# Mamba, feed-forward and expert block on eight cores: small weights packed, first B rows spread by TensorE, side stages laid out anew

## The chip, the cores and the metric

One Trainium2 chip, all eight of its cores. Each core takes one of the eight batch rows and runs the same program on it; the cores exchange nothing. A core has TensorE (PE in the profile), VectorE (DVE), ScalarE (ACT), GpSimd (POOL) and SyncE (SP), which here issues every transfer. The metric is the device time in microseconds of the slowest core.

## What is computed

The input is x with shape (8, 1024, 256). Cut to what matters, the reference is

```python
xn = layernorm(x)
# 1. mamba: d_inner 512, 16 states, convolution of 4 taps
xs, z = split(xn @ in_proj_w.T)
xs = silu(causal_conv(xs, conv_w) + conv_b)
dt_r, Bm, Cm = split(xs @ x_proj_w.T)                # 16 + 16 + 16 columns
dt = softplus(dt_r @ dt_proj_w.T + dt_proj_b)
h[t] = exp(dt * A) * h[t-1] + dt * Bm[t] * xs        # per channel and state
y[t] = sum over states of h[t] * Cm[t]
a = ((y + D * xs) * silu(z)) @ out_proj_w.T
# 2. two layers behind it
h1 = ln1(a + xn)
h2 = ln2(leaky(h1 @ f1 + b) @ f2 + b + h1)
# 3. eight experts, two of them chosen per token
gates = softmax over the top 2 of (cosine(xn, centroids) + xn @ w_route)
moe = sum over experts of gates * (gelu(xn @ w1 + b1) @ w2 + b2)
out = x + h2 + moe
```

## The kernel before

**Tiling.** A core's 1024 tokens are 8 tiles of 128 and are cut into three pieces of 256, 512 and 256 tokens (k = 0, 1, 2). In each piece the recurrence runs over 16 states, and in each state over 4 groups of 128 channels: 3 x 16 x 4 = 192 scans, each one VectorE instruction (`scan`, L905). A state of a piece is called q, from 0 to 47.

**The main loop.** For each scan ScalarE makes exp(dt*A) (`make_dA`, L1118), GpSimd makes the product of dt*xs with the row of B that belongs to the state (`make_bu`, L1381, as a rule one instruction for the four groups of a state), and SyncE fetches that row, spread over all 128 partitions, from a small DRAM copy of B (`spread_b`, L501, into one of the `bbc` buffers). TensorE turns the result of four scans round (`turn`, L588: 4 transposes into a bank `hT`), and VectorE adds the turned state, times C, to y (`add_up`, L918). The main loop of an engine is its function `main`.

**Side stages.** Everything else runs beside that loop: normalising and turning x (L599), in-projection (L606), the taps of the convolution (L957), the projection to dt, B and C (L611, copied to `brows` by L1145), dt (L617, softplus in L1151 to L1161, GpSimd's part in L1442 and L1447), D times xs (`skip`, L625), the turning of C (`turn_c`, L635, copied to `cT` by L999), z (L714), the output projection (L725), the two layers (L742, L750), the experts' two products (`m1` L864, `m2` L885), the routing (L854) and the gates (logits L1515 and L1518, the largest two L1083, their weights L1522 to L1532).

**What sets the order.** Each engine runs its instructions in program order. Where a side stage stands between the scans is set by a table `SLOT` (from L31): a number is the scan before which a piece of work is due. On each engine a function `weave` runs the main loop slot by slot and lets the streams of side work go whose number has come; a number lower than the one before it in its stream means that the piece follows directly. What all engines do ahead of the first scan stands in functions called `fill` (and `begin` on ScalarE), and slots below zero order that part.

**The start.** SyncE's `fill` issues 16 loads one by one: x of the first piece, the identity, half of in_proj (`win_s`), `wconv`, `bconv`, then `d_s`, `wx_s`, `wdt_s`, `nega` (A_log), centroids, routing weights, `mb1`, the rest of x, the other half of in_proj and `m1`. TensorE waits for `win_s`, `wconv` and `bconv` together (`s_win`, 3 x 16) before the in-projection. Once ScalarE has copied dt_r, B and C of the first 256 tokens to `brows`, SyncE stores B to DRAM and reads the rows of the first states back into `bbc`. The ten loads of the later weights (`rest`) are placed by `SLOT` as well.

## Time and profile before

| | |
|---|---|
| time, median of 3 runs | 358.01 us (357.45 to 358.66) |
| profiled execution, its own time | 360.2 us |
| span of its slowest core (core 5) | 358.4 us |
| spans of cores 0 to 7 | 356.6, 357.6, 350.9, 349.3, 356.4, 358.4, 349.0, 345.3 us |
| core 5 busy: PE, DVE, ACT, POOL | 293.8, 288.3, 203.5, 226.6 us |

The span goes from the first to the last instruction of a core; 1.8 us of the profiled execution's own time lie around it, and that execution took 2.2 us more than the median. Times in the rows are microseconds from the start of the span. The granted clock is a share of TensorE's full speed (2.4 GHz); 0.50 is its lower level, 1.2 GHz, and a mean over a stretch lies between.

### The profile page before, as it was taken

How to read it: one execution, taken by the hardware profiler on the slowest of the kernel's cores; microseconds unless marked ns; L12 is line 12 of the kernel's file. 1: busy time of each engine (PE TensorE's matmuls, PEld its weight loads, DVE VectorE, ACT ScalarE, POOL GpSimd, SP SyncE). 2: the span in 40 equal slices, each digit the busy share in tenths (PEclk: the TensorE clock that was granted, in tenths of full speed). 3: DMA queues.
4: the chain of work that ended last, by engine and by line, in shares of the span. 5: the costliest groups of instructions: out<-in, count | busy, mean ns of one | idle time of the engine just before them, and what ended most of it. 6: DMA issues, size and time to landing. Idle time of an engine off the chain costs nothing.

```text
span 358.4 us, 4004 instructions; the slowest of 8 cores (345.3 to 358.4 us)
## 1 busy us (share of the span) xinstructions
PE 293.8 (82%) x1254; PEld 204.6 (57%) x1254; DVE 288.3 (80%) x458; ACT 203.5 (57%) x367; POOL 226.6 (63%) x195
## 2 busy tenths in 40 slices
PE   4859899988969959989989788856589499998775
PEld 3644354443545647867877644433367376787564
DVE  2574996866876688699899989999996899998623
ACT  1486658888698344258774435647744465544121
POOL 3238543059976769488296959676889785553311
PEclk9998886877877765888877979985569789999899
DMA  6915682010014650000311102101562110000100
GB/s 144 231 51 132 143 236 75 30 35 0 15 42 109 117 88 30 29 2 0 91 45 44 30 31 47 41 32 59 100 78 65 53 60 30 0 2 0 59 2 29
DMA packets 15765, 21.56 MB, mean 60 GB/s; under 512 B 2616, under 2 KB 10336, under 8 KB 15488
## 3 DMA queue, kind: packets, MB, share of 16 engines
q1 hardware_dynamic: 15744, 21.31, 24.1%
q8 instruction: 10, 0.16, 0.2%
q14 instruction: 11, 0.09, 0.1%
HBM read 20.16 MB, written 1.15 MB: 59 GB/s over the span
## 4 chain that ended last, share of the span: by engine, by line
PE 40%; DVE 25%; ACT 16%; issue 10%; POOL 5%; DMA 2%; SPq 1%; DVEq 0%; POOLq 0%; ACTq 0%
DVE hrows L905 14%; DVE y L918 8%; PE hT L588 6%; PE side_ps L714 5%; PE moe_ps L864 4%; PE side_ps L725 4%; PE pre_ps L606 3%; POOL bu L1381 3%; PE moe_ps L885 3%; PE side_ps L742 2%; ACT dA L1118 2%; DMA bconv_s<-in_bconv 2%; ACT hid L1364 2%; POOL hid L1539 1%; PE side_ps L720 1%
## 5 line engine op out<-in xcount | busy, mean ns | idle before, releaser
L1381 POOL TENSOR_TENSOR bu<-xs,bbc 128x1024 f32<-128x1024 f32 (+2 forms) x66 | 151.1, 2297 | 31.4 <-DVE hrows L905 23.8
L1118 ACT ACTIVATE dA<-dt,nega 128x256 f32<-128x256 f32 (+1 forms) x180 | 92.6, 544 | 59.8 <-DVE hrows L905 59.4
L905 DVE TENSOR_TENSOR_SCAN hrows<-dA,carry,bu 128x256 f32<-128x256 f32 (+1 forms) x124 | 120.7, 993 | 0.8 <-POOL bu L1381 0.8
L588 PE MATMUL hT<-ident,hrows 128*128 128x128 f32 x512 | 93.6, 327 | 29.3 <-DVE y L918 14.5
L918 DVE SCALAR_TENSOR_TENSOR y<-hT,cT,y 128x512 f32<-128x512 f32 x128 | 93.3, 730 | 23.0 <-PE hT L588 22.9
L588 PEld LDWEIGHTS hT<-ident,hrows 128*128 128x128 f32 x512 | 72.4, 167 | 63.3 <-DVE hrows L905 25.2
L905 DVE TENSOR_TENSOR_SCAN hrows<-dA,bu 128x256 f32<-128x256 f32 x56 | 36.1, 676 | 13.2 <-ACT dA L1118 10.7
L864 PE MATMUL moe_ps<-xnT,m_s 128*128 128x512 f32 x64 | 36.8, 704 | 3.5 <-ACT hid L1352 2.3
L885 PE MATMUL moe_ps<-m_s,hid 128*128 128x256 f32 x128 | 33.6, 413 | 0.0
L885 PEld LDWEIGHTS moe_ps<-m_s,hid 128*128 128x128 f32 x128 | 26.4, 210 | 4.1
L1539 POOL TENSOR_TENSOR hid<-hid,grow 128x512 f32<-128x512 f32 x16 | 21.0, 1327 | 11.5 <-DMA grow<-g_rows 10.5
L864 PEld LDWEIGHTS moe_ps<-xnT,m_s 128*128 128x128 f32 x64 | 12.8, 221 | 15.9 <-issue 10.8
L714 PE MATMUL side_ps<-win_s,xnT 128*128 128x512 f32 x32 | 20.9, 791 | 0.3 <-ACT gz L1278 0.2
L1352 ACT ACTIVATE hid<-moe_ps,mb_s 128x512 f32<-128x512 f32 x16 | 10.9, 681 | 13.9 <-PE moe_ps L864 13.9
L606 PE MATMUL pre_ps<-xnT,win_s 128*128 128x256 f32 (+1 forms) x28 | 12.3, 593 | 4.3 <-DMA bconv_s<-in_bconv 1.9
L1389 POOL COPY carry<-hrows 128x4 f32<-128x4 f32 x32 | 6.2, 193 | 14.5 <-DVE hrows L905 14.5
L725 PE MATMUL side_ps<-wout_s,yT 128*128 128x256 f32 x48 | 13.8, 439 | 1.4 <-ACT yT L1271 1.4
L1489 POOL TENSOR_TENSOR post_rs<-post_ve,mhalf 128x1 f32<-128x1 f32 x4 | 2.2, 554 | 18.2 <-DVE post_ve L1038 18.2
L742 PE MATMUL side_ps<-h1T,f_s 128*128 128x256 f32 (+1 forms) x32 | 12.3, 521 | 0.8 <-ACT h1T L1301 0.4
L957 DVE SCALAR_TENSOR_TENSOR pre_ps<-xpad,wconv_s,pre_ps 128x256 f32<-128x256 f32 (+1 forms) x14 | 7.9, 563 | 5.9 <-ACT pre_ps L1142 5.6
L750 PE MATMUL side_ps<-f_s,yT 128*128 128x256 f32 x48 | 12.1, 399 | 0.0
L725 PEld LDWEIGHTS side_ps<-wout_s,yT 128*128 128x128 f32 x48 | 10.1, 221 | 3.5 <-ACT yT L1271 2.1
(213 smaller groups left out, 384.8 us busy)
## 6 DMA issues: line engine op xcount, KB each, us to landing
bbc<-b_rows SPq DMA_DIRECT2D x31, 256.0 KB, 3.8
grow<-g_rows SPq DMA_DIRECT2D x16, 256.0 KB, 3.8
m_s<-in_m SPq DMA_DIRECT2D x2, 1024.0 KB, 11.7
win_s<-in_win SPq DMA_DIRECT2D x2, 512.0 KB, 7.7
f_s<-in_f SPq DMA_DIRECT2D x2, 512.0 KB, 13.1
...
```

The source lines that it names most:

```text
L588: t = pe.transpose(hT[i % NHT][:, g * P:(g + 1) * P], hrows[:, (q * G + g) % (GROUPS * G), at:at + P], ident[:, :])
L606: t = pe.matmul(bank[:, i * W[k]:(i + 1) * W[k]], win_s[:, kk, g * P:(g + 1) * P], xnT[:, kk, tokens(k)], start=(kk == 0), stop=(kk == K - 1))
L714: t = pe.matmul(side_ps[:, :], xnT[:, kk, j * P:(j + 1) * P], win_s[:, kk, DI:2 * DI], start=(kk == 0), stop=(kk == K - 1))
L725: pe.matmul(bank[:, n * DM:(n + 1) * DM], yT[:, g, j % J * P:(j % J + 1) * P], wout_s[:, g, :], start=(g == 0), stop=False)
L742: t = pe.matmul(bank[:, i * W[k]:(i + 1) * W[k]], f1_s[:, kk, m * P:(m + 1) * P], h1T[:, kk, h_held(k)], start=(kk == 0), stop=(kk == K - 1))
L864: t = pe.matmul(moe_ps[:, :], m1_s[:, ex, kk, :], xnT[:, kk, m * T:(m + 1) * T], start=(kk == 0), stop=(kk == K - 1))
L885: t = pe.matmul(bank, hid[:, ex, n * P:(n + 1) * P], m2_s[:, ex, :], start=False, stop=(ex == E - 1))
L905: dve.tensor_tensor_scan(hrows[:, s % (GROUPS * G), 0:W[k]], dA_tile(s), bu_tile(i)[:, r, :], carry[:, n, g:g + 1] if k else 0.0, ALU.mult ...
L918: dve.scalar_tensor_tensor(out=y[:, j % RING, :], in0=hT[i % NHT][:, :], scalar=cT[:, j, n:n + 1], in1=y[:, j % RING, :], op0=ALU.mult, op ...
L1118: act.activation(dA_tile(s), dt[:, g, held(k)], ACT.Exp, scale=nega[:, g, n:n + 1]).then_inc(s_dA, 1)
L1381: pool.tensor_tensor(bu_tile(i), xs[:, blk, held(k)], b_row(q).unsqueeze(1).to_broadcast([P, n, W[k]]), ALU.mult).then_inc(s_bu, 1)
L1539: pool.tensor_tensor(hid[:, ex, :], hid[:, ex, :], grow[i % 2][:, :], ALU.mult).then_inc(s_mg, 1)
```

## The change

1. Ten small weights (conv weights and bias, the projection to dt/B/C, A_log, D, `mb1`, `fb1`, ln1, `fb2`) are laid side by side on the host and come in one transfer of 128 x 298 numbers, `small`. SyncE's `fill` issues 11 loads instead of 16, `rest` 7 instead of 10. `wdt` and `mb2` come with 65 rows instead of 128. TensorE waits for `win_s` alone before the in-projection.
2. The B rows of the states q = 0 and q = 1, 2 aren't fetched from DRAM: three products of `brows` with a column of the identity (`lay_b`) spread them over the partitions in PSUM, and VectorE copies them to `bbc` (two copies, 128x256 and 128x512).
3. The DRAM copy of B is kept piece by piece, so that a load of two rows reads one run of 2 KB instead of two of 1 KB.
4. ScalarE makes exp(dt*A) of the first two scans ahead of the third softplus.
5. All numbers of `SLOT` are others.

```diff
 SLOT = {
...
-    "pool_soft": ((30.98, 40.49), (96.43,)),
-    "dve_cT": ((48.11,), (95.98,)),
+    "pool_soft": ((36.13, -70.45), (115.87,)),
+    "dve_cT": ((52.84,), (132.47,)),
...
-    "dve_top": ((27.52,), (103.6,)),
+    "dve_top": ((13.65,), (102.44,)),
...
-        b_dram = nc.dram_tensor("b_rows", [DS, L], F32).ap()
+        b_dram = [nc.dram_tensor(f"b_rows{k}", [DS, W[k]], F32).ap() for k in range(NP)]
...
+        WIDTHS = (G * DC, G, G * XW, G * DS, G, E, F, 2 * K, K)
+        small = sb("small", [P, sum(WIDTHS)])
+        def columns(i):
+            return small[:, sum(WIDTHS[:i]):sum(WIDTHS[:i + 1])]
+        wconv_s = columns(0).rearrange("p (g c) -> p g c", g=G)
+        bconv_s = columns(1)
...
+        lay_bank = (dA[2], moe_ps)
...
-        N_WIN, N_WFIRST, N_WREST, N_WMOE = 3 * 16, 7 * 16, 9 * 16, 16
+        N_WFIRST, N_WREST, N_WMOE = 3 * 16, 6 * 16, 16
...
+        LOCAL = 2
+        def loaded(q):
+            i = LOAD_OF[q]
+            if i < LOCAL:
+                return s_bps, i + 1
+            return s_bbc[i % NBB], 16 * (i // NBB + 1 - (i % NBB < LOCAL))
...
-                for dst, src in ((win_s[:, :, 0:DI], win[:, :, 0:DI]), (wconv_s[:, :, :], wconv), (bconv_s[:, :], bconv)):
-                    eng.dma_start(dst, src).then_inc(s_win, 16)
-                for dst, src in ((d_s[:, :], dvec), (wx_s[:, :, :], wx), (wdt_s[:, :], wdt), (nega[:, :, :], alog), (cent_s, cent),
-                                 (wrc_s[:, :, 0:E], wroute), (mb1_s[:, :], mb1)):
+                eng.dma_start(win_s[:, :, 0:DI], win[:, :, 0:DI]).then_inc(s_win, 16)
+                eng.dma_start(small[:, :], packed).then_inc(s_packed, 16)
+                for dst, src in ((wdt_s[0:ONES + 1, :], wdt), (cent_s, cent), (wrc_s[:, :, 0:E], wroute)):
                     eng.dma_start(dst, src).then_inc(s_wfirst, 16)
...
-                for i in range(NBB):
+                for i in range(LOCAL, NBB):
                     spread_b(i)
...
+            def lay_b(i):
+                for at, q in enumerate(LOADS[i]):
+                    t = pe.matmul(lay_bank[i][:, at * W[0]:(at + 1) * W[0]], ident[0:XW, DTR + q:DTR + q + 1].to_broadcast([XW, P]),
+                                  brows[0:XW, 0:W[0]], start=True, stop=True)
+                t.then_inc(s_bmm, 1)
...
-                w.wait_ge(s_win, N_WIN)
+                w.wait_ge(s_win, 16)
                 for g in range(G):
                     project_in(0, (g,), in_bank[g])
...
                 for i, gs in enumerate(SOFT[0]):
                     project_dt(0, gs, dt_bank[i])
+                    if i < LOCAL:
+                        lay_b(i)
...
                 for i, gs in enumerate(SOFT[0]):
                     blk = blocks(gs)
+                    if i < LOCAL:
+                        n = len(LOADS[i]) * W[0]
+                        w.wait_ge(s_bmm, i + 1)
+                        dve.tensor_copy(bbc[i][:, 0:n], lay_bank[i][:, 0:n]).then_inc(s_bps, 1)
...
-            made = [0]
+            made = [2]
...
                 for i, gs in enumerate(SOFT[0]):
+                    if i == len(SOFT[0]) - 1:
+                        for s in range(2):
+                            make_dA(s)
                     w.wait_ge(s_dtmm, i + 1)
                     soft(i, gs, 0, halves(dt_bank[i], W[0])[:, 0:len(gs), :])
```

Three places show the new order; line numbers are those of the kernel named. ScalarE, from the last step of the second softplus to the first exp(dt*A) of the loop, before:

```order
L1161 ACTIVATE sp<-sp 128x256
L1151 ACTIVATE sp<-dA 128x512
L1159 ACTIVATE sp<-sp 128x512
L1161 ACTIVATE sp<-sp 128x512
L1195 ACTIVATE y<-hT 128x512 x2
L1197 ACTIVATE cT<-moe_ps 128x32
L1198 ACTIVATE gz,css<-h 8x256
L1206 ACTIVATE xnT<-pre_ps 128x512
L1206 ACTIVATE xnT<-moe_ps 128x512
L1118 ACTIVATE dA<-dt,nega 128x256 x5
```

and the same place after (`nega` is now a part of `small`):

```order
L1194 ACTIVATE sp<-sp 128x256
L1151 ACTIVATE dA<-dt,small 128x256 x2
L1184 ACTIVATE sp<-dA 128x512
L1192 ACTIVATE sp<-sp 128x512
L1194 ACTIVATE sp<-sp 128x512
L1231 ACTIVATE y<-hT 128x512 x2
L1233 ACTIVATE cT<-moe_ps 128x32
L1234 ACTIVATE gz,css<-h 8x256
L1242 ACTIVATE xnT<-pre_ps 128x512
L1242 ACTIVATE xnT<-moe_ps 128x512
L1314 ACTIVATE gz<-side_ps 128x512
L1151 ACTIVATE dA<-dt,small 128x256 x3
```

Two exps stand ahead of the third softplus; the others stand behind one copy of z more than before.

GpSimd, from its last work on the conv padding to the products of the first state (`css` is the scale of the centroids, which VectorE needs for an instruction that stands ahead of its first scan), before:

```order
L1436 COPY xpad<-xpad 128x4x3
L1496 TENSOR_SCALAR css<-css 8x1
L1498 TENSOR_TENSOR css<-css,mhalf 8x1
L1503 TENSOR_TENSOR gq<-pre_mv,pre_rs 128x4
L1505 TENSOR_TENSOR gss<-gq,pre_rs 128x4
L1507 TENSOR_SCALAR gss<-gss 128x4
L1509 TENSOR_TENSOR ginv<-gss,mhalf 128x4
L1381 TENSOR_TENSOR bu<-xs,bbc 128x256 x2
L1381 TENSOR_TENSOR bu<-xs,bbc 128x512
```

after:

```order
L1471 COPY xpad<-xpad 128x4x3
L1417 TENSOR_TENSOR bu<-xs,bbc 128x256 x2
L1417 TENSOR_TENSOR bu<-xs,bbc 128x512
L1531 TENSOR_SCALAR css<-css 8x1
L1533 TENSOR_TENSOR css<-css,mhalf 8x1
L1538 TENSOR_TENSOR gq<-pre_mv,pre_rs 128x4
L1540 TENSOR_TENSOR gss<-gq,pre_rs 128x4
L1542 TENSOR_SCALAR gss<-gss 128x4
L1544 TENSOR_TENSOR ginv<-gss,mhalf 128x4
```

The products of the first state now stand ahead of the scale and of the gates' norms.

TensorE in the second half of piece 1, where z of the first tiles and the in-projection of piece 2 stand between turns (a turn is 4 transposes `hT<-ident,hrows`, half a state here), before:

```order
L588 MATMUL hT<-ident,hrows 128x128 x8
L714 MATMUL side_ps<-win_s,xnT 128x512 x2
L588 MATMUL hT<-ident,hrows 128x128 x4
L714 MATMUL side_ps<-win_s,xnT 128x512 x2
L606 MATMUL pre_ps<-xnT,win_s 128x256 x4
L588 MATMUL hT<-ident,hrows 128x128 x4
L714 MATMUL side_ps<-win_s,xnT 128x512 x2
L760 MATMUL side_ps<-fb_col,f_s 128x1 x8
L588 MATMUL hT<-ident,hrows 128x128 x4
L606 MATMUL pre_ps<-xnT,win_s 128x256 x4
```

after:

```order
L604 MATMUL hT<-ident,hrows 128x128 x8
L622 MATMUL pre_ps<-xnT,win_s 128x256 x4
L741 MATMUL side_ps<-win_s,xnT 128x512 x2
L604 MATMUL hT<-ident,hrows 128x128 x8
L741 MATMUL side_ps<-win_s,xnT 128x512 x4
L604 MATMUL hT<-ident,hrows 128x128 x8
L622 MATMUL pre_ps<-xnT,win_s 128x256 x4
L787 MATMUL side_ps<-small,f_s 128x1 x8
```

The blocks stand in pairs with two turns between the pairs, where single and double blocks had one turn between them.

## Rows read from the trace of the kernel before

**Rows 1.** The page's chain that ended last, by engine:
```profile
PE 40%; DVE 25%; ACT 16%; issue 10%; POOL 5%; DMA 2%; SPq 1%; DVEq 0%; POOLq 0%; ACTq 0%
```
**Rows 2.** Spans and mean granted clock of two cores:
```profile
core 0: 356.6 us, clock 0.827
...
core 5: 358.4 us, clock 0.822
```
**Rows 3.** Waits of core 5's DVE: waiting, releaser, us, times, longest:
```profile
DVE y L918 <- PE hT L588: 22.9, 16, 3.6
DVE hrows L905 <- ACT dA L1118: 10.7, 7, 4.2
```
**Rows 4.** Timeline, PE, in-projection of core 5: start, us, operation, [idle, releaser]:
```profile
9.48 2.04 PE L606 MATMUL pre_ps<-xnT,win_s 128*128 128x256 f32 x4 [1.92 <-DMA bconv_s<-in_bconv]
```
**Rows 5.** The same on core 0:
```profile
8.13 2.08 PE L606 MATMUL pre_ps<-xnT,win_s 128*128 128x256 f32 x4 [0.52 <-DVE xnT L966]
```
**Rows 6.** Timeline of core 5, DVE up to the first scans:
```profile
7.60 0.42 DVE L966 COPY xnT<-dA 128x256 f32<-128x256 f32 x1 [1.21 <-PE dA L599]
...
25.15 0.69 DVE L978 SCALAR_TENSOR_TENSOR dt<-dA,sp 128x512 f32<-128x512 f32 x1 [0.43 <-ACT sp L1161]
...
27.68 0.34 DVE L1069 TENSOR_SCALAR h<-h,css 8x256 f32<-8x256 f32 x1 [0.46 <-POOL css L1498]
32.24 2.43 DVE L905 TENSOR_TENSOR_SCAN hrows<-dA,bu 128x256 f32<-128x256 f32 x4 [4.22 <-ACT dA L1118]
```
**Rows 7.** Timeline of core 5, ACT from the second softplus on:
```profile
22.89 0.42 ACT L1161 ACTIVATE sp<-sp 128x256 f32<-128x256 f32 x1
...
30.84 0.60 ACT L1206 ACTIVATE xnT<-moe_ps 128x512 f32<-128x512 f32 x1 [3.25 <-PE moe_ps L599]
31.34 2.06 ACT L1118 ACTIVATE dA<-dt,nega 128x256 f32<-128x256 f32 x5
```
**Rows 8.** Timeline of core 5, POOL ahead of the first scan:
```profile
27.08 0.56 POOL L1498 TENSOR_TENSOR css<-css,mhalf 8x1 f32<-8x1 f32 x1
...
29.52 2.64 POOL L1381 TENSOR_TENSOR bu<-xs,bbc 128x256 f32<-128x256 f32 x3
```
**Rows 9.** Timeline of core 5, PE: dt, z ahead of a turn of x, z later:
```profile
21.07 1.03 PE L617 MATMUL dA<-brows,wdt_s 128*128 128x256 f32 x4
...
26.79 3.58 PE L714 MATMUL side_ps<-win_s,xnT 128*128 128x512 f32 x4
...
105.12 3.48 PE L714 MATMUL side_ps<-win_s,xnT 128*128 128x512 f32 x4
109.88 2.39 PE L714 MATMUL side_ps<-win_s,xnT 128*128 128x512 f32 x4
```
**Rows 10.** Timeline of core 5, DVE, the idle stretches spoken of, 50 to 130 us:
```profile
56.63 0.75 DVE L918 SCALAR_TENSOR_TENSOR y<-hT,cT,y 128x512 f32<-128x512 f32 x1 [3.37 <-PE hT L588]
...
74.48 1.27 DVE L905 TENSOR_TENSOR_SCAN hrows<-dA,bu 128x256 f32<-128x256 f32 x2 [2.51 <-POOL bu L1381]
...
85.30 0.69 DVE L905 TENSOR_TENSOR_SCAN hrows<-dA,bu 128x256 f32<-128x256 f32 x1 [2.51 <-ACT dA L1118]
...
101.85 0.23 DVE L999 COPY cT<-pre_ps 128x64 f32<-128x64 f32 x1 [2.03 <-PE pre_ps L635]
...
118.01 0.75 DVE L918 SCALAR_TENSOR_TENSOR y<-hT,cT,y 128x512 f32<-128x512 f32 x1 [2.50 <-PE hT L588]
```
**Rows 11.** Timeline of core 5, POOL, gates and dt in piece 0:
```profile
71.82 0.25 POOL L1522 TENSOR_TENSOR gex<-gl,gtop 128x32 f32<-128x32 f32 x1 [8.33 <-DVE gtop L1083]
...
80.56 2.35 POOL L1442 TENSOR_TENSOR dt<-dt,sp 128x1024 f32<-128x1024 f32 x1 [3.60 <-ACT sp L1156]
82.86 2.34 POOL L1381 TENSOR_TENSOR bu<-xs,bbc 128x1024 f32<-128x1024 f32 x1
```
**Rows 12.** Stretches of core 5: us, busy PE, PEld, DVE, ACT, POOL (x), PEclk, DMA, GB/s:
```profile
100.00:120.00 20.00, 16.92 (x57) 9.17 (x55) 13.51 (x23) 16.97 (x27) 14.52 (x13) 0.76 0.30 88
...
240.00:260.00 20.00, 11.80 (x44) 7.86 (x44) 20.00 (x23) 13.76 (x18) 15.54 (x10) 0.50 0.34 72
```

More of the change, by code:

```diff
@@ L131, in build_block @@
     G = DI // P
-    DC = wconv.shape[2]
-    DS = alog.shape[2]
-    XW = wx.shape[2]
+    DC, DS, XW = sizes
     DTR = XW - 2 * DS
@@ L666, in fill @@
                     skip(0, j, skip_bank0[n])
+                w.wait_ge(s_bps, LOCAL)
                 turn_c(0, moe_ps)
```

196 lines of the change are left out of this document (96 added, 100 removed).

## The prediction, made before the changed kernel ran

> **What bounds the kernel now.** The spans come first: core 5 ends last, core 0 about 2 us before it [rows 2], so a change has to help cores of both kinds. The chain that ended last is shared: TensorE holds 40% of it, VectorE 25%, ScalarE 16% [rows 1]. No single engine is the bound; the places where one waits for another are. So next come VectorE's waits, since it does the scans and the sums and everything in the loop ends there: 22.9 us for turned states, in 16 waits of at most 3.6, and 10.7 us for exp(dt*A), in 7 of at most 4.2 [rows 3]. The reader is to see that these are many waits of 1 to 4 us, each at a place where a side stage stands ahead of what the loop needs. A table that moves side stages can take such a wait away only where the engine it waits for has slack; where TensorE is full, it moves the wait. Last comes the timeline, of which three regions matter: the start (to 32 us, no scan runs), piece 0 (to about 105 us), and the last third of piece 1 (to about 130 us).
>
> **The start.** On core 5 the in-projection begins at 9.48 us, 1.92 us after TensorE was free, and what ended the wait was the load of the conv bias [rows 4], the fifth one issued. On core 0 the same step begins at 8.13 and waited for VectorE's copy of xnT, not for a load [rows 5]. The packed load takes the bias out of that wait. Core 5's copy of xnT ends at 7.60 + 0.42 = 8.02 [rows 6], so the step can begin at about 8.05: 1.4 us earlier on core 5, nothing on core 0. If `win_s` itself should land late, it is less. `small` is needed only behind the first block, 2.04 us later.
>
> From there on everything moves by 1.4, and then the order is new. The second softplus ended at 22.89 + 0.42 = 23.31 [rows 7] and now ends at 21.9. VectorE has two copies more; 0.42 for 128x256 (the copy of xnT), up to 0.69 for 128x512 (the operation on dt of that size) [rows 6]. Copy, dt, product, copy, dt make 0.42 + 0.42 + 0.42 + 0.69 + 0.42 = 2.4, so dt of the second channel group is there at about 24.0, and its exp, 2.06 / 5 = 0.41 [rows 7], at 24.5. The third softplus stands behind that exp. It took from 23.3 to 25.1 (dt of groups 2 and 3 began when it ended [rows 6]), 1.85, and ends at 26.4. Two operations of 0.69 give 27.8, GpSimd's last product of the first state, half of 2.64 [rows 8], 29.1. Now the scale of the centroids, which stands behind these products: two operations, about 0.9 in all (the second 0.56), 30.0; VectorE's scaling with it, 0.34 [rows 6], 30.4. Then the first scan, before at 32.24 behind exps that began at 31.34, held up by a turn of x behind a z block of 3.58 us [rows 7, 9]. So **-1.7 us** on core 5, rounded down for the gaps between steps. The ends: 0 if the chain over the scale takes as long as the old one, -3.1 if it is not late at all. The three spreading products on TensorE are hidden: a product of this shape takes at most 2.04 / 4 = 0.51 [rows 4], the third dt projection was done at 22.1 [rows 9], and ScalarE came to it at 23.3; uncovered they would cost 1.5. On cores of core 0's kind the start gains about 0.3 only, but these cores are 1.8 us shorter.
>
> **Loads.** The reads of B rows in one run, and the later weights behind them, I put at 0: in the loop no load is among VectorE's waits (the two largest stand in [rows 3]; the one that names a load is for the first x). Ends: -0.5 and 0.5.
>
> **Gates (piece 0).** `dve_top` moves from slot 27.52 to 13.65. Before, GpSimd stood 8.33 us for VectorE's largest two with the next product behind them [rows 11], and VectorE then waited 2.51 us for that product [rows 10]. With the largest two 14 scans earlier GpSimd does not stand there. Late next is ScalarE, which makes exps close to need all through piece 0; I take **-1.5** of the 2.51. Ends 0 and -2.5. The expert blocks 0 and 1 now stand as a pair ahead of a turn; the wait of 3.37 at 56.63 [rows 10] stays there, by up to 2.4 (one more block, [rows 9]) longer or, with more turns ahead of it, shorter: 0, ends -2 and 2.4.
>
> **dt (piece 0).** GpSimd stood 3.60 us for the softplus with dt's sum, 2.35 us, and the next product, 2.34, behind it; that product ended at 85.2 [rows 11], just when the scan that waited 2.51 us began [rows 10]. `pool_soft` goes from 30.98 to 36.13, behind one product more. The exp that the row names came at the same time, so part stays: **-1.5**, ends 0 and -2.5. The later halves come as three operations in a row, 3 x 2.35 = 7 us, between two products; a state lasts about 4 us on VectorE (four scans and two sums), and three product buffers hold two states of lead, 8 us. Covered, and up to 3 us if the lead is one state only.
>
> **C of piece 1.** VectorE waited 2.03 us for the turn of C in front of a scan [rows 10]. The copy `cT` goes from slot 48.11 to 52.84, the turn stays. **-1.5**, ends 0 and -2.0.
>
> **z and the in-projection of piece 2.** In 100 to 120 us VectorE is busy 13.51 of 20 and TensorE 16.92 [rows 12]; the longest single wait is 2.50, at a double block [rows 10]. Seven blocks of about 2.4 us [rows 9] now stand in pairs over eight turns instead of singly over six. Two more turns bring VectorE about 2 us of work each beside the same TensorE work (two scans 1.27, a sum 0.75, [rows 10]): up to -4.0. But a pair holds a turn back by twice 2.4, and each of three pairs can cost what the one cost: up to +5. I take **-1.0**, nearest to the row of the double block.
>
> **C and y of piece 2** move to slots 127 to 132, the very boundary of the piece, where before they had thirty scans to spare. The wait is of the kind of the 2.03 row: **+0.7**, ends 0 and 2.0. Expert products, output projection and the tail stand where they stood, within two turns: 0.
>
> **Sum:** -1.7 - 1.5 - 1.5 - 1.5 - 1.0 + 0.7 = -6.5 on core 5; 360.2 - 6.5 = 353.7 for the profiled execution, and since that stood 2.2 above the median of 358.0, 351.5. Core 0 gives 356.6 - 5.1 = 351.5 of span against 358.4 - 6.5 = 351.9, the same.
>
> **The rivals.**
> *Waits only move.* ScalarE and TensorE are close to full in piece 0 and late piece 1, and what one wait frees the next takes: only the start and half of the gates and dt are left, -1.7 - 1.5 + 0.7 = -2.5, 355.5. For it speaks that the 2.51 at 85.30 is put down to an exp [rows 10].
> *More goes.* VectorE's two large kinds of waits, 33.6 us together [rows 3], are loop waits but for the 4.22 of the first scan [rows 6]; if a third of the remaining 29 goes, -10, and -1.7: 346.3. Against it: the work of the full engines is the same.
> *Slower, by the clock.* In late piece 1 a z block took 3.48 us at one time and 2.39 five us later [rows 9]: this is TensorE at a lower granted clock. Where it was busy 11.80 of 20 us the clock was 0.50, where 16.92 it was 0.76 [rows 12]. Spread over eight turns with waits between them, the blocks could fall to the lower clock: 7 x (3.48 - 2.39) = 7.6 on top of the forecast, 359.1 or more. It decides once the clock in 105 to 130 us falls to 0.50 for all of it. The Trainium skill (TensorE: Matmul & The Clock Gate, section What's actually happening) says that the throttled clock is the default and activity releases it; the rows just named agree, and by that rule laying blocks apart is what costs here.
> *The spread rows bring nothing*: the first scan still waits, for the scale of the centroids, until 32.2. Then 353.2.
>
> **How the numbers follow.** A difference under 0.3%, 1.1 us, can't be told from none. Forecast, 0.40, 349 to 354, all faster. Waits only move, 0.22, 354 to 357.5: 0.17 faster, 0.04 same, 0.01 slower. More goes, 0.12, 342 to 349: faster. Spread rows bring nothing, 0.06: faster. Clock, 0.20, 357 to 362: 0.06 same, 0.14 slower. Faster 0.75, same 0.10, slower 0.15. From 345 to 359 half of the second and half of the clock's case lie outside (0.06 and 0.10), so that is the range.
>
> **What would show it.** In-projection on core 5 at 8.1 us; first scan at 30.4, behind the scaling of the centroids; no wait of GpSimd for the largest two over 1 us; no wait of VectorE over 1.5 us for a product or an exp in 55 to 95 us; the copy `cT` without a wait; the waits around the pairs of z blocks at 4 us or less in all; a wait of some 0.7 at the start of piece 2. It is wrong where the start gains less than 1 us on core 5, where the pairs cost VectorE more than 7 us, or where the granted clock in that stretch is near 0.50.

## The result, and the profile after

The changed kernel takes **343.5 us** (342.2 to 343.7, 4 runs) against 358.34 us (357.45 to 358.89, 4 runs) of the kernel before beside it: a ratio of 0.9584 [0.9545, 0.9623]. The prediction of 351.5 had the direction; the gain is 14.8 us where it said 6.5, and the time lies below the range.

The page's chain by engine, to be read beside [rows 1]: TensorE's share went from 40% to 55%, VectorE's from 25% to 16%.

```profile
PE 55%; DVE 16%; issue 9%; POOL 8%; ACT 8%; DMA 3%; DVEq 0%; SPq 0%; POOLq 0%; ACTq 0%
```

Spans and granted clocks of cores 2 and 5 ([rows 2]):

```profile
core 2: 341.9 us, clock 0.842
...
core 5: 336.4 us, clock 0.914
```

In both kernels some cores run an execution at a lower mean clock, and which ones changes from run to run, so I compare stages over the cores with a mean clock of at least 0.868 in the profiled execution, a ratio leaves the executions out that this made long, and a time below without a ratio is too scattered to decide anything. The table has, for them, the mean time from one scan to another (scan 0 is the first; piece 1 begins at 64, piece 2 at 128), and the mean span, each good to 0.1 us; e1, e2 and e13 come below.

| | to scan 0 | 0–4 | 4–16 | 16–52 | 52–76 | 76–128 | 128–144 | 144–191 | rest | span |
|---|---|---|---|---|---|---|---|---|---|---|
| before | 30.7 | 4.2 | 22.8 | 43.4 | 46.6 | 100.8 | 24.7 | 49.7 | 25.7 | 348.6 |
| after | 30.8 | 7.9 | 21.2 | 37.7 | 41.3 | 99.6 | 21.6 | 49.1 | 25.9 | 335.1 |
| difference | 0.1 | 3.7 | -1.6 | -5.7 | -5.3 | -1.2 | -3.1 | -0.6 | 0.2 | -13.5 |
| e1 | 31.3 | 6.7 | 22.7 | 44.2 | 46.1 | 100.7 | 25.7 | 50.0 | 25.8 | 353.2 |
| e2 | 29.9 | 7.0 | 21.0 | 38.0 | 42.0 | 99.3 | 22.6 | 49.0 | 26.0 | 334.8 |
| e13 | 28.9 | 7.0 | 21.3 | 37.6 | 41.3 | 99.8 | 21.4 | 49.1 | 26.0 | 332.4 |

So the start lost 2 us up to scan 16, and three stretches gained 14. In these three the gain is VectorE's idle time: on the same cores it stood idle 9.1 us from scan 16 to 52 before and 1.8 to 3.7 after, 7.1 to 7.8 and 1.3 to 1.9 from 52 to 76, 4.6 to 7.1 and 1.5 to 2.2 from 128 to 144. VectorE's waits on core 5 ([rows 3]: 22.9 and 10.7 us before):

```profile
DVE y L945 <- PE hT L604: 9.7, 11, 5.6
...
DVE hrows L932 <- ACT dA L1151: 1.8, 5, 0.6
```

Of the 33.6 us, 11.5 are left, and one wait of 5.6 is half of that. Core 5 had the lower mean clock before; core 6 of the kernel before, at the higher one, had 25.7:

```profile
DVE y L918 <- PE hT L588: 16.5, 10, 4.2
DVE hrows L905 <- ACT dA L1118: 9.2, 6, 4.2
```

VectorE's timeline on core 5 of after shows where they stand (between 60.39 and 131.82 no other idle stretch is over 0.7 us):

```profile
26.14 0.69 DVE L1009 SCALAR_TENSOR_TENSOR dt<-dA,sp 128x512 f32<-128x512 f32 x1 [1.93 <-ACT sp L1194]
...
30.03 0.34 DVE L1100 TENSOR_SCALAR h<-h,css 8x256 f32<-8x256 f32 x1 [0.87 <-POOL css L1533]
30.30 1.25 DVE L932 TENSOR_TENSOR_SCAN hrows<-dA,bu 128x256 f32<-128x256 f32 x2
...
34.32 1.55 DVE L984 SCALAR_TENSOR_TENSOR pre_ps<-xpad,small,pre_ps 128x512 f32<-128x512 f32 x2 [0.94 <-ACT pre_ps L1175]
...
60.39 0.75 DVE L945 SCALAR_TENSOR_TENSOR y<-hT,cT,y 128x512 f32<-128x512 f32 x1 [5.63 <-PE hT L604]
...
100.34 0.75 DVE L945 SCALAR_TENSOR_TENSOR y<-hT,cT,y 128x512 f32<-128x512 f32 x1 [0.53 <-PE hT L604]
105.77 0.69 DVE L932 TENSOR_TENSOR_SCAN hrows<-dA,bu 128x256 f32<-128x256 f32 x1 [0.47 <-ACT dA L1151]
131.82 0.75 DVE L945 SCALAR_TENSOR_TENSOR y<-hT,cT,y 128x512 f32<-128x512 f32 x1 [0.27 <-PE hT L604]
```

TensorE's timeline on core 5, the in-projection of piece 0 ([rows 4]), the first dt product, the spreading products, z and the in-projection of piece 1, then late piece 1 ([rows 9]; L787 is the fold, 8 products of one column for the layers' bias, which the trace shows as 16):

```profile
8.03 2.08 PE L622 MATMUL pre_ps<-xnT,win_s 128*128 128x256 f32 x4 [0.52 <-DVE xnT L993]
...
18.89 0.70 PE L633 MATMUL side_ps<-brows,wdt_s 65*128 65x256 f32 x2 [0.70 <-ACT brows L1178]
19.52 0.69 PE L657 MATMUL dA<-brows,ident 48*128 48x256 f32 x2
...
20.78 1.13 PE L657 MATMUL moe_ps<-brows,ident 48*128 48x256 f32 x4
...
25.36 3.78 PE L741 MATMUL side_ps<-win_s,xnT 128*128 128x512 f32 x4
...
30.88 1.98 PE L622 MATMUL pre_ps<-xnT,win_s 128*128 128x512 f32 x4 [0.74 <-ACT xnT L1242]
...
105.42 1.99 PE L622 MATMUL pre_ps<-xnT,win_s 128*128 128x256 f32 x8 [0.80 <-ACT xnT L1242]
107.49 1.98 PE L741 MATMUL side_ps<-win_s,xnT 128*128 128x512 f32 x4
...
110.70 1.98 PE L741 MATMUL side_ps<-win_s,xnT 128*128 128x512 f32 x4 [0.36 <-ACT gz L1314]
...
116.12 1.89 PE L622 MATMUL pre_ps<-xnT,win_s 128*128 128x256 f32 x8
118.14 1.92 PE L787 MATMUL side_ps<-small,f_s 128*128 128x1 f32 x16
```

Every block of late piece 1 shown takes 1.9 to 2.0 us; the first z block, ahead of them, takes 1.88 us here but 1.88 to 3.56 over the cores (3.13 to 3.48 before). In the kernel before the second in-projection block stood behind the fold and a turn, and took 3.1 to 3.7 us on every core; on core 6:

```profile
112.62 1.89 PE L606 MATMUL pre_ps<-xnT,win_s 128*128 128x256 f32 x8
...
117.44 1.92 PE L760 MATMUL side_ps<-fb_col,f_s 128*128 128x1 f32 x16 [0.78 <-ACT gz L1278]
...
119.80 3.68 PE L606 MATMUL pre_ps<-xnT,win_s 128*128 128x256 f32 x8
```

GpSimd's wait for the largest two on core 5 of after ([rows 11]: 8.33):

```profile
53.43 0.25 POOL L1557 TENSOR_TENSOR gex<-gl,gtop 128x32 f32<-128x32 f32 x1 [1.46 <-DVE gtop L1114]
```

Stretches of core 5 ([rows 12]; us, busy PE, PEld, DVE, ACT, POOL, PEclk, DMA share, GB/s):

```profile
22.00:30.00 8.00, 8.00 (x26) 4.98 (x26) 5.13 (x10) 4.58 (x12) 4.18 (x8) 0.57 0.18 35
100.00:120.00 20.00, 17.09 (x79) 10.58 (x77) 19.01 (x27) 15.13 (x24) 16.98 (x14) 1.00 0.55 119
```

In 100 to 120 us VectorE is busy 19.0 of 20 us, and the granted clock is 1.00, that is 2.4 GHz. Core 5 had 13.5 and 0.76 before, but at the lower mean clock; the fair row of before is core 6's:

```profile
100.00:120.00 20.00, 16.41 (x69) 10.06 (x70) 16.49 (x29) 15.35 (x24) 16.34 (x14) 0.91 0.31 100
```

Over all cores of the table the clock of this stretch was 0.84 to 0.91 before and 0.93 to 1.00 after. The kernel before also has a long wait behind it, on core 6 the longest one between scans 52 and 76, where core 5 of after has none over 0.6 us:

```profile
139.86 0.75 DVE L918 SCALAR_TENSOR_TENSOR y<-hT,cT,y 128x512 f32<-128x512 f32 x1 [2.32 <-PE hT L588]
```

### The profile page after: what moved, and what is told of

Read it like the earlier page. It is cut to its first block, busy times and chain, and to the rows that moved or that the text cites. A ratio compares the mean times of both kernels' runs of the same rounds, so it can differ in the third digit from the quotient of the medians.

```text
span 341.9 us, 4010 instructions; the slowest of 8 cores (332.8 to 341.9 us)
## 1 busy us (share of the span) xinstructions
PE 287.4 (84%) x1260; PEld 199.8 (58%) x1260; DVE 292.7 (86%) x460; ACT 202.6 (59%) x367; POOL 227.3 (66%) x195
## 4 chain that ended last, share of the span: by engine, by line
PE 55%; DVE 16%; issue 9%; POOL 8%; ACT 8%; DMA 3%; DVEq 0%; SPq 0%; POOLq 0%; ACTq 0%
PE hT L604 11%; DVE hrows L932 9%; PE moe_ps L912 7%; PE moe_ps L891 5%; DVE y L945 5%; PE side_ps L741 4%; POOL bu L1417 4%; PE side_ps L769 3%; PE side_ps L752 2%; PE pre_ps L622 2%; PE side_ps L777 2%; PE pre_ps L627 2%; POOL hid L1574 2%; DMA grow<-g_rows 2%; PE side_ps L747 1%
## 5 line engine op out<-in xcount | busy, mean ns | idle before, releaser
L1151 ACT ACTIVATE dA<-dt,small 128x256 f32<-128x256 f32 (+1 forms) x180 | 91.8, 540 | 48.0 <-DVE hrows L932 46.6
L604 PE MATMUL hT<-ident,hrows 128*128 128x128 f32 x512 | 88.1, 313 | 25.0 <-DVE y L945 19.8
L604 PEld LDWEIGHTS hT<-ident,hrows 128*128 128x128 f32 x512 | 67.9, 159 | 55.2 <-DVE y L945 25.6
L891 PE MATMUL moe_ps<-xnT,m_s 128*128 128x512 f32 x64 | 37.4, 715 | 0.8 <-ACT hid L1388 0.8
L912 PE MATMUL moe_ps<-m_s,hid 128*128 128x256 f32 x128 | 32.4, 401 | 0.0
L1574 POOL TENSOR_TENSOR hid<-hid,grow 128x512 f32<-128x512 f32 x16 | 21.8, 1370 | 7.8 <-DMA grow<-g_rows 7.5
L1425 POOL COPY carry<-hrows 128x4 f32<-128x4 f32 x32 | 6.0, 187 | 22.7 <-DVE hrows L932 22.7
L1388 ACT ACTIVATE hid<-moe_ps,small 128x512 f32<-128x512 f32 x16 | 10.9, 680 | 11.2 <-PE moe_ps L891 11.0
L741 PEld LDWEIGHTS side_ps<-win_s,xnT 128*128 128x128 f32 x32 | 7.4, 248 | 10.5 <-issue 6.6
L752 PE MATMUL side_ps<-wout_s,yT 128*128 128x256 f32 x48 | 12.4, 405 | 0.2 <-ACT yT L1307 0.2
L622 PE MATMUL pre_ps<-xnT,win_s 128*128 128x256 f32 (+1 forms) x28 | 10.5, 515 | 1.2 <-ACT xnT L1242 0.7
L984 DVE SCALAR_TENSOR_TENSOR pre_ps<-xpad,small,pre_ps 128x256 f32<-128x256 f32 (+1 forms) x14 | 7.9, 561 | 3.9 <-ACT pre_ps L1175 3.6
```

What stands on the lines that cost most here:

```text
L604: t = pe.transpose(hT[i % NHT][:, g * P:(g + 1) * P], hrows[:, (q * G + g) % (GROUPS * G), at:at + P], ident[:, :])
L741: t = pe.matmul(side_ps[:, :], xnT[:, kk, j * P:(j + 1) * P], win_s[:, kk, DI:2 * DI], start=(kk == 0), stop=(kk == K - 1))
L752: pe.matmul(bank[:, n * DM:(n + 1) * DM], yT[:, g, j % J * P:(j % J + 1) * P], wout_s[:, g, :], start=(g == 0), stop=False)
L891: t = pe.matmul(moe_ps[:, :], m1_s[:, ex, kk, :], xnT[:, kk, m * T:(m + 1) * T], start=(kk == 0), stop=(kk == K - 1))
L912: t = pe.matmul(bank, hid[:, ex, n * P:(n + 1) * P], m2_s[:, ex, :], start=False, stop=(ex == E - 1))
L1151: act.activation(dA_tile(s), dt[:, g, held(k)], ACT.Exp, scale=nega[:, g, n:n + 1]).then_inc(s_dA, 1)
```

## The experiments

Each changes either the kernel before or the changed one ("after"). Scan times and spans are means over the same kind of cores as in the table.

**Code and table apart.** First all code of the change with the old numbers of `SLOT`, then the old code with the new numbers; only the later loads (`sp_rest`) keep what fits their count.

```diff
 SLOT = {
...
-    "dve_cT": ((52.84,), (132.47,)),
+    "dve_cT": ((48.11,), (95.98,)),
...
```

> The changed kernel with the old numbers of SLOT in every row (only the row for the later weights keeps its new numbers, since it has seven entries): packed weights, spread B rows, reads in one run and the two early exps alone. Theory A (the table): these edits only move the start, by 1.4 to 2 us, so 355.5 to 357 us. Rival B (the code): the loads and the start bring most of the gain, so 346 to 350 us.

361.87 us, ratio 1.0072 [0.9998, 1.0147].

```diff
 SLOT = {
...
-    "dve_cT": ((48.11,), (95.98,)),
+    "dve_cT": ((52.84,), (132.47,)),
...
```

> The kernel before with the new numbers of SLOT (its ten later weights keep their old places): the table alone. Theory A: 345 to 347 us, 2 us or so above the changed kernel's 343.5. Rival B: 352 to 356 us.

342.16 us, ratio 0.9509 [0.9458, 0.9561]. All of the gain is the new numbers'. In the stage table above, the code alone is even late by 3.1 us at scan 4 and never catches up.

**Late piece 1 in the old order.** z of the last four tiles, the in-projection of piece 2 and its taps as before, in the changed kernel:

```diff
-    "pe_in": ((-33.53, -34.45, -0.18, 6.14), (59.61, 66.52)),
+    "pe_in": ((-33.53, -34.45, -0.18, 6.14), (59.52, 63.95)),
-    "pe_z": ((-27.13, -8.97, 6.99, -0.12, 54.83, 59.73, 62.54, 38.06),),
+    "pe_z": ((-27.13, -8.97, 6.99, -0.12, 52.01, 56.01, 58.52, 60.51),),
...
```

> The changed kernel, with z of tiles 4 to 7 and the in-projection, its copies and the taps of piece 2 at the old numbers of SLOT (late piece 1). Theory A says that this region alone, scans 52 to 76, gives 5 to 7 us: 348.5 to 350.5 us, with idle stretches of VectorE of 0.5 to 2.5 us back at scans 56 to 74. Rival C (the region gained only because TensorE came to it without a backlog from piece 0): 343.5 to 345 us, no idle stretch over 1 us there.

348.8 us (344.96 to 355.04), ratio 0.9635 [0.9588, 0.9682]. Scans 52 to 76 take 47.3 us instead of 41.3. TensorE and VectorE on core 5:

```profile
117.53 3.29 PE L622 MATMUL pre_ps<-xnT,win_s 128*128 128x256 f32 x8 [2.70 <-DVE xs L984]
```

```profile
112.72 0.75 DVE L945 SCALAR_TENSOR_TENSOR y<-hT,cT,y 128x512 f32<-128x512 f32 x1 [2.46 <-PE hT L604]
```

The second block of the in-projection needs the bank `pre_ps` and waits until VectorE's taps have emptied it: the two blocks stand so close that the first one's taps aren't done. Behind the 2.70 us of idleness the block takes 3.29 us where it took 1.89. In after four turns and three z blocks lie between the two, here two turns and one block; before, the fold stood there too (its new place is kept here) and filled that time.

**Only z in single blocks**, in-projection behind the third:

```diff
-    "pe_z": ((-27.13, -8.97, 6.99, -0.12, 54.83, 59.73, 62.54, 38.06),),
+    "pe_z": ((-27.13, -8.97, 6.99, -0.12, 52.01, 56.01, 58.52, 60.51),),
-    "act_z": ((-6.65, 2.36, 4.79, -5.57, 55.51, 59.53, 62.17, 64.52),),
+    "act_z": ((-6.65, 2.36, 4.79, -5.57, 51.51, 56.46, 58.99, 62.47),),
```

> The changed kernel, with z of tiles 4 to 7 alone at the old numbers: singles with a turn between, the in-projection of piece 2 behind the third of them instead of behind the first. The prediction said that pairs cost more than singles: then 342 us or less, 1 us below the changed kernel. Theory D (what counts is that the first in-projection comes early, so that its taps free the bank before the second one is due, and TensorE neither waits nor loses its clock): 2 to 3 us above it, with a wait of VectorE of 2 to 2.5 us at the double block of z and in-projection, near scan 62, and none at the output projection, near scan 72, where e3 had 2.7.

350.17 us, ratio 0.9779 [0.9701, 0.9857]; 45.0 us from 52 to 76. Both in-projection blocks take 1.89 us, and VectorE waits at the blocks (core 5). The last z block waits 2.19 us for its bank on all four cores; it then takes 1.98 us on three of them and 3.60 on core 5, while the stretch is about as long on all (44.3 to 45.9 us, 44.7 on core 4, where no block of it is slow). So this loss needs no slow block:

```profile
103.62 0.69 DVE L932 TENSOR_TENSOR_SCAN hrows<-dA,bu 128x256 f32<-128x256 f32 x1 [1.10 <-ACT dA L1151]
...
110.13 0.75 DVE L945 SCALAR_TENSOR_TENSOR y<-hT,cT,y 128x512 f32<-128x512 f32 x1 [2.18 <-PE hT L604]
```

```profile
112.28 3.60 PE L741 MATMUL side_ps<-win_s,xnT 128*128 128x512 f32 x4 [2.19 <-ACT gz L1314]
```

**Only the in-projection of piece 2 ahead of z**, in the kernel before:

```diff
-    "pe_in": ((-15, -2.97, 6, 6.02), (59.52, 63.95)),
+    "pe_in": ((-15, -2.97, 6, 6.02), (55.5, 66.52)),
...
```

> The kernel before with one thing moved in late piece 1: the in-projection of piece 2 stands behind the first z block instead of behind the third, its second half two turns later than before, with the new places of its copies and taps; z blocks stay singles, and all else of SLOT is old. Theory D (an early first in-projection frees its bank in time, so TensorE neither waits for the taps nor falls to its lower clock at the output projection): scans 52 to 76 take 4 to 5 us less than in the kernel before (46.6 on undisturbed cores), 353.5 to 355 us. The prediction's view (the same blocks, so the gain is 1 us or comes from pairs over more turns): 357 us.

355.69 us (352.65 to 366.94) against 360.05, too scattered for a ratio; 44.1 us from 52 to 76 against 46.6 (two cores).

**Both, in the kernel before**, without the fold and with it:

```diff
-    "pe_in": ((-15, -2.97, 6, 6.02), (59.52, 63.95)),
+    "pe_in": ((-15, -2.97, 6, 6.02), (59.61, 66.52)),
-    "pe_z": ((-1, 6.01, 6.03, 11.08, 52.01, 56.01, 58.52, 60.51),),
+    "pe_z": ((-1, 6.01, 6.03, 11.08, 54.83, 59.73, 62.54, 38.06),),
...
```

> The kernel before with the new places of z of tiles 4 to 7 and of the in-projection, copies and taps of piece 2, and nothing else. Theory D: scans 52 to 76 take 41.5 to 42.5 us instead of 47.4 (mean of eight cores), 353 us. Rival C (only with piece 0 laid out anew, since TensorE comes to the region behind the scans): 44 to 45 us there, 355.5 us.

356.95 us, ratio 0.9976 [0.9901, 1.005]: nothing that can be told from none. The scans from 52 to 64 go faster than in after (15.9 us against 17.2), and then comes one wait. TensorE and VectorE on core 4:

```profile
115.75 3.54 PE L760 MATMUL side_ps<-fb_col,f_s 128*128 128x1 f32 x16 [3.17 <-ACT gz L1278]
119.16 1.95 PE L588 MATMUL hT<-ident,hrows 128*128 128x128 f32 x8
120.90 3.62 PE L606 MATMUL pre_ps<-xnT,win_s 128*128 128x256 f32 x8
```

```profile
120.29 0.75 DVE L918 SCALAR_TENSOR_TENSOR y<-hT,cT,y 128x512 f32<-128x512 f32 x1 [4.75 <-PE hT L588]
```

The fold's products stand between the last z pair and the turns, wait for the bank of z, and hold the turns back; the in-projection block behind them takes 3.62 us. With the fold at its new place as well:

```diff
-    "pe_fold": ((51.89,),),
-    "dve_fold": ((65.96,),),
+    "pe_fold": ((67.15,),),
+    "dve_fold": ((67.39,),),
```

> e14 with the folding of fb2 (L760, 2 us on TensorE) at its new place too, behind the second in-projection instead of behind the pair of z blocks; all else as in the kernel before. Theory D: the wait of 4.75 us behind the z pair goes to 2 or less, scans 52 to 76 take 41.5 to 43 us, 353 us in all. Rival C (TensorE comes to the region behind the scans unless piece 0 is laid out anew): 44 us or more, 355.5 us or more.

354.51 us, ratio 0.9879 [0.9735, 1.0024], by the time still not to be told from none; 43.0 us from 52 to 76, 3.6 of the 5.3 us: 41.5 to 42.0 on cores 0, 1 and 4, as in after, and 44.0 to 44.4 on the other three. The fold now stands behind the block; on the same core 4 VectorE has no wait over 0.6 us from scan 52 to 72, and the block is fast:

```profile
116.31 1.89 PE L606 MATMUL pre_ps<-xnT,win_s 128*128 128x256 f32 x8
118.34 1.92 PE L760 MATMUL side_ps<-fb_col,f_s 128*128 128x1 f32 x16
```

**Piece 0 of the table alone**, in the kernel before, and then with late piece 1:

```diff
-    "dve_top": ((27.52,), (103.6,)),
+    "dve_top": ((13.65,), (103.6,)),
...
```

> The kernel before with the new numbers of SLOT for all that prepares piece 1 and for the gates and first products of the first four tiles (scans 0 to 52 or so), the old ones elsewhere. The prediction's terms for gates, dt and C sum to -4.5: 353.5 us. If more goes there, as the trace of the changed kernel says (scan 52 comes 5.9 us earlier on an undisturbed core): 352 us. If the gain there is eaten by late piece 1: 356 to 358 us.

357.08 us (350.52 to 359.38) against 358.18, no ratio. But scan 52 comes at 95.5 instead of 101.1; then the old late piece 1 takes 48.8 us instead of 46.6.

> The kernel before with the new places of all that e7 and e17 move: piece 0's preparation and gates, and late piece 1's z, in-projection, taps and folding. Later stages stand at their old places. If the two add, e7's -2.9 of span and e17's; by the trace of the changed kernel scan 76 comes 10 to 12 us earlier than in the kernel before: 347 to 348 us. Whatever is then left to the changed kernel's 343.5 belongs to the stages behind scan 76.

350.99 us (342.72 to 359.43) against 359.44, no ratio; scan 52 at 94.3, and 42.6 us from there to 76. With both parts scan 128 is at 237.5, as in after (238.5). Mean span 337.1.

**The second output projection.** The stages around the output of piece 1 (512 tokens, due in scans 128 to 144) as before, in after, and the reverse, the new numbers alone in the kernel before:

```diff
-    "pe_turn_y": ((69.62, 43.77), (131.65, 124.43, 139.69, 119.28)),
-    "pe_out": ((70.84,), (134.65, 143.66)),
+    "pe_turn_y": ((69.62, 43.77), (131.01, 132.04, 136.97, 138.54)),
+    "pe_out": ((70.84,), (122.96, 130.41)),
...
```

> The changed kernel, with the turning of y and the output projection of piece 2's first half (four tiles, scans 132 to 142) at the old numbers. Theory A: the longest wait there goes from 0.5 to 1.9 us back to 3.5, so 2 to 3 us slower, 345.5 to 346.5 us. Rival C: no change, 343.5.

346.48 us (340.78 to 349.46), no ratio; scans 128 to 144 take 23.5 us instead of 21.6. VectorE on core 6:

```profile
252.72 0.75 DVE L945 SCALAR_TENSOR_TENSOR y<-hT,cT,y 128x512 f32<-128x512 f32 x1 [2.71 <-PE hT L604]
260.32 0.75 DVE L945 SCALAR_TENSOR_TENSOR y<-hT,cT,y 128x512 f32<-128x512 f32 x1 [1.01 <-PE hT L604]
```

The kernel before has the same pair there (core 6):

```profile
262.52 0.75 DVE L918 SCALAR_TENSOR_TENSOR y<-hT,cT,y 128x512 f32<-128x512 f32 x1 [3.55 <-PE hT L588]
270.12 0.75 DVE L918 SCALAR_TENSOR_TENSOR y<-hT,cT,y 128x512 f32<-128x512 f32 x1 [1.01 <-PE hT L588]
```

> The kernel before with the new places of the turning of y and of the output projection of piece 2's first half alone (the turning of two tiles two turns ahead of their projection). By the trace: scans 128 to 144 take 22.5 to 23 us instead of 24.9, and VectorE's wait of 3.6 there becomes 1 to 2; 355.5 to 356.5 us. The prediction's view (they stood within two turns of the old place, so nothing): 358 us.

359.41 us (355.39 to 370.31) against 359.01, no ratio; 23.5 us instead of 24.7 in that stretch. So these numbers are worth 1.2 to 1.9 of its 3.1 us, and no gain in the end is shown for them in the old table (mean span 349.9, before 348.6).

**The start.** Exps of the first two scans behind the third softplus; the B rows fetched from DRAM again; both; and another order of the start with the exps behind:

```diff
-                    if i == len(SOFT[0]) - 1:
-                        for s in range(2):
-                            make_dA(s)
                     w.wait_ge(s_dtmm, i + 1)
                     soft(i, gs, 0, halves(dt_bank[i], W[0])[:, 0:len(gs), :])
+                for s in range(2):
+                    make_dA(s)
```

> The changed kernel with the two early exps moved from ahead of the third softplus to behind it. They hold that softplus up by 1 to 2 us. Theory F (what counts for scan 4 is TensorE: the taps that stand ahead of it wait for the in-projection of piece 1): the first scan up to 2 us earlier, scan 4 at the same time within 0.5, 343.5 us. Rival (the chain over softplus, product and scale that the prediction followed): scan 4 1.5 to 2 us earlier, 342 us.

352.12 us (343.15 to 355.24), no ratio; first scan 29.7 instead of 30.8, scan 4 at 38.2 instead of 38.7.

```diff
-        LOCAL = 2
+        LOCAL = 0
...
```

> The changed kernel without the spreading of B rows: states 0 to 2 are read back from DRAM as before, no spreading products on TensorE and no copies on VectorE; packed weights, early exps and the new table stay. If the spread rows help by what they claim: the first scan 1 to 2 us later, 344.5 to 345.5 us. If they cost on TensorE what they save (the table alone on the old code had scan 4 1.8 us earlier than the changed kernel): scan 4 at the same time or up to 1.5 us earlier, 342 to 343.5 us.

350.18 us (343.12 to 352.06), no ratio; first scan 29.0, scan 4 at 36.0, but on two cores only (over all eight 29.2 and 37.4, in after 30.5 and 38.8).

```diff
-        LOCAL = 2
+        LOCAL = 0
...
-            made = [2]
+            made = [0]
...
-                    if i == len(SOFT[0]) - 1:
-                        for s in range(2):
-                            make_dA(s)
```

> The changed kernel without the spread rows (read from DRAM as before) and without the early exps: packed weights, reads in one run, new table. Theory F (the spreading products stand on TensorE ahead of the in-projection of piece 1, and scan 4 waits for that): scan 4 some 1.5 to 2.5 us earlier than in the changed kernel (38.8 as the mean of eight cores), and 1 to 2 us less in all. Rival (the spread rows help): scan 4 later, 1 us more in all.

343.67 us (336.18 to 345.96), no ratio; beside it after, once more, on the same chip:

> The changed kernel beside the three above, on their chip. Against e13 it tells what the spread rows and early exps are worth: Theory F says that it is the slower one by 1 to 2 us, with scan 4 at 38.5 to 39 us; the rival says that it is the faster one by 1 us.

344.21 us, ratio 0.9596 [0.9536, 0.9656]. By the time the two can't be told apart; by the scans e13 is ahead by 2.8 us at scan 4 and by 2.7 in the span, and no core of its profiled execution was over 334.4. Three profiles of after have mean spans of 335.1, 336.0 and 336.7, e13 332.4; only e11's two cores had less (330.3). TensorE on core 4, the in-projection of piece 0, z and the in-projection of piece 1, then VectorE's first taps of piece 1 and the stretch from 22 to 30 us:

```profile
9.24 1.10 PE L622 MATMUL pre_ps<-xnT,win_s 128*128 128x256 f32 x4 [2.02 <-DMA win_s<-in_win]
...
22.76 1.99 PE L741 MATMUL side_ps<-win_s,xnT 128*128 128x512 f32 x4
...
27.71 1.98 PE L622 MATMUL pre_ps<-xnT,win_s 128*128 128x512 f32 x4 [0.74 <-ACT xnT L1239]
```

```profile
32.38 1.51 DVE L984 SCALAR_TENSOR_TENSOR pre_ps<-xpad,small,pre_ps 128x512 f32<-128x512 f32 x2
```

```profile
22.00:30.00 8.00, 6.09 (x26) 3.16 (x25) 4.91 (x12) 7.43 (x18) 4.70 (x9) 1.00 0.36 85
```

Against after on core 5, z is 2.6 us earlier and takes 1.99 us instead of 3.78, and the in-projection is 3.2 us earlier, though that core began 1.2 us later (9.24 against 8.03). The taps then begin at 32.38 without a wait, in after at 34.32 with one.

GpSimd's last product of the first state shows why the spread rows bring no earlier first scan. In after (core 5) the row is there, and the product waits for dt behind the third softplus; in e13 (core 4) the products wait for the row, and the last of the three ends at about the same time (28.76 against 29.01):

```profile
27.64 1.37 POOL L1417 TENSOR_TENSOR bu<-xs,bbc 128x512 f32<-128x512 f32 x1 [2.62 <-DVE xs L1013]
```

```profile
25.92 2.84 POOL L1414 TENSOR_TENSOR bu<-xs,bbc 128x256 f32<-128x256 f32 x3 [2.73 <-DMA bbc<-b_rows]
```

```diff
-    "pe_z": ((-27.13, -8.97, 6.99, -0.12, 54.83, 59.73, 62.54, 38.06),),
-    "dve_cent": ((-2.78, 8.51),),
+    "pe_z": ((-9.0, -8.97, 6.99, -0.12, 54.83, 59.73, 62.54, 38.06),),
+    "dve_cent": ((4.2, 8.51),),
...
```

> The changed kernel with the start laid out anew: the two exps behind the third softplus, the scaling of the centroids behind scan 4 instead of ahead of scan 0, and the first z block behind the in-projection of piece 1 instead of ahead of it. Theory F: the in-projection of piece 1 begins 2 to 3 us earlier, scan 4 comes 2 to 3 us earlier (36 instead of 38.7 on undisturbed cores), and the whole takes 341.5 to 343 us. Rival (later waits on TensorE, which has the same work, take it back by scan 16): 343.5 us.

349.26 us (346.98 to 358.17), no ratio: the first scan comes 2.9 us earlier (27.9) and scan 4 2.7 later (41.4; two cores). The in-projection is now the first long block on TensorE and takes the 3.78 us that z took in after, and VectorE waits at both groups of taps (core 2):

```profile
30.71 3.78 PE L622 MATMUL pre_ps<-xnT,win_s 128*128 128x512 f32 x4 [0.69 <-ACT xnT L1241]
```

```profile
35.94 1.55 DVE L984 SCALAR_TENSOR_TENSOR pre_ps<-xpad,small,pre_ps 128x512 f32<-128x512 f32 x2 [3.22 <-ACT pre_ps L1175]
...
40.54 1.55 DVE L984 SCALAR_TENSOR_TENSOR moe_ps<-xpad,small,moe_ps 128x512 f32<-128x512 f32 x2 [2.27 <-ACT moe_ps L1175]
```

**The pair of expert blocks apart**, in e2:

```diff
-    "pe_m1": ((13.9, -18.54, 22.9, 27.58, 31.97, 37.67, 40.68, 45.39), (99.95, 101.02, 103.43, 106.48, 108.48, 110.5, 113.02, 115.57)),
+    "pe_m1": ((13.9, 17.0, 22.9, 27.58, 31.97, 37.67, 40.68, 45.39), (99.95, 101.02, 103.43, 106.48, 108.48, 110.5, 113.02, 115.57)),
```

> The kernel before with the new table (as e2), and the second expert block two turns behind the first instead of next to it. In e2 VectorE waits 3.2 us for a turn behind that pair, in the changed kernel 5.3. Theory A: the pair's wait shrinks by 1.5 to 2 us, so 340.5 us against e2's 342.2. Rival: the wait comes back at the next turn or at the projection behind it, 342 us.

343.64 us (339.69 to 351.74), no ratio. Scan 16 is 3.0 us earlier than in e2 (54.9 against 57.9), scan 24 is not (67.8 in both), and the mean span is 334.8 in both: the wait only moved.

**After again**, for the scatter:

> The changed kernel once more, on the chip of the next three, so that they have it beside them. If the packed weights, the spread rows and the early exps are worth nothing with the new table either, it lies within 1 us of the new table on the old code (342.2 us in the run before); if they are worth their 1.2 us at the first scan, 1 to 2 us below.

345.7 us (341.37 to 351.62) against 358.18; scan 4 at 39.1, mean span 336.7. It lies in neither of the two cases expected, and so decides nothing.

## Why the prediction was right or wrong

**The start (-1.7): the chain held on core 5, its end point was the wrong one.** In-projection on core 5 at 8.03 (8.1 was said), GpSimd's scale ready at 29.99 (30.0), VectorE behind it after 0.87 us of waiting, first scan at 30.30 (30.4; the prediction's own terms, 21.9 + 2.4, give 24.3 where it went on with 24.0, so 30.7). Over all eight cores the first scan came 0.8 us earlier (31.3 to 30.5), over those of the table not at all. And what follows was not asked. The new table puts six taps of piece 1 between scan 3 and scan 4, where two stood; they need TensorE's in-projection of piece 1, and that stands behind the spreading products and z. The step that failed is "The three spreading products on TensorE are hidden": they hid behind the softplus, not ahead of this in-projection. They took 1.8 us there, and the z block behind them ran at 3.78 us; with the rows fetched from DRAM both go away (e13). The early exps hold the third softplus up too (VectorE waits 1.93 us for it at 26.14), and e10, which puts them back, is 0.5 us earlier at scan 4. So of the rivals *The spread rows bring nothing* stood nearest on this step, and it was too mild: they made the first scan no earlier (30.8 in after, 29.0 in e11 without them), and at scan 4 they cost 2.8 us. The packed load did what was said on core 5. What it is worth beyond that no run isolates: e13, which has it and the reads in one run, is at scan 4 0.8 to 1.0 us ahead of four runs of the old code with the new numbers for piece 0 (36.0 as the mean of eight cores; e2, e7, e8 and e18 36.8 to 37.0). Its load of the first B row took 3.9 us, against 5.1 to 5.3 in before, e2 and e8.

**The pair of expert blocks (0, up to 2.4).** The wait of 3.37 became 5.63 on core 5, at the end of the range given. It costs nothing in the end, as e8 shows.

**Gates, dt and C of piece 1 (-4.5): a little small in the sum, the shares not shown.** Scans 16 to 52 took 5.7 us less. GpSimd's wait fell from 8.33 to 1.46 (under 1 was said), and no product, exp or turn of C is waited for by more than 0.5 us between 60 and 106. e7 takes the same 37.7 us there with piece 0 of the table alone; how the gain divides among the three wasn't tried. *Waits only move* fails on this stretch, but it describes e7 as a whole: 5.6 us won at scan 52, 2.9 left in the mean span.

**z and the in-projection (-1.0): mis-sized, the largest miss.** Measured 5.3 us. The prediction weighed two more turns (-4) against a turn held back by a pair of blocks (+5) and stayed in the middle. The pairs' price was not paid: in all 1.3 us of waits from 98 to 132 (0.53, 0.47, 0.27). What the old order cost was more than the one wait of 2.50 that it was priced by: of the 7.1 to 7.8 us that VectorE stood idle there, 2.32 on core 6 came at 139.86, behind the 130 us to which the prediction looked. And two costs were not seen, since they are TensorE's. With the fold ahead of the second in-projection block that block is slow: 3.62 us in e14, 1.89 in e17, and only the fold's place differs (in e14 TensorE also stood still for 3.17 us ahead of the fold). And in the new surroundings the old order makes the second block wait 2.70 us for the taps of the first, since the fold no longer fills that time (e3). Going back costs 6.0 us (e3) or, for z alone, 3.7 (e6); of the parts alone the in-projection first gains 2.5 (e9), with z 1.3 (e14), with z and the fold 3.6 (e17). So the parts don't add up. The price of a held turn is real, as e14 shows with 4.75 us where the fold joins the pair; the new table avoids it.

**C and y of piece 2 (+0.7), output projection (0): the one did not come, the other was put at nothing.** There is no wait for C at scan 128. The output projection stood "within two turns", and that was taken for nothing, but these two turns are where the old table had 3.55 and 1.01 us of waits: VectorE's waits near 260 us would have priced it. e4 and e15 give 1.9 and 1.2 of the 3.1 us, and e18, which has the earlier parts of the table new and these numbers old, 0.7; what carries the remainder wasn't separated.

**The clock.** The rival *Slower, by the clock* went the other way. In 100 to 120 us the clock was 0.93 to 1.00 on the cores of the table, where it had been 0.84 to 0.91, and in the mean over 105 to 130 us it was 0.75 to 0.93 on all eight cores, not 0.50 for all of it. The Trainium skill (TensorE: Matmul & The Clock Gate, section What's actually happening) says that the throttled clock is the default and activity releases it; in e3 the trace agrees (3.29 us behind 2.70 of idleness, 1.89 in after), and by that rule a wait is paid twice there, once as the wait and once in the speed of the next block. It is not so for every wait: in e6 a z block behind 2.19 us of idleness took 1.98 us on three cores and 3.60 on the fourth. And at the start the trace does not agree: TensorE was busy 8.00 of 8 us at 0.57 (below), and there the measurement decides. The prediction used the rule only against the change.

**The time.** In the mean span the start was 3.9 us too hopeful (2.2 lost up to scan 16 against 1.7 won), and the other stretches together 11 too timid (-15.7 against -4.8): the two misses go against each other. The terms that put the time at 343.5 instead of 351.5 are z and the in-projection (-5.3 where -1.0 was said) and scans 128 to 144 (-3.1 where +0.7 and 0 were); 76 to 128 gave another 1.2 that no term had and no run explains. *More goes* (346.3) came nearest, without naming a place; it took a third of VectorE's loop waits away, and from core 6 before to core 5 after about half went (25.7 to 11.5, of the 25.7 4.2 ahead of the first scan).
